# A cross-attention and feed-forward layer on one core: the normalised x loaded transposed instead of transposed on TensorE

**Profiler page.** The page is one execution under the profiler, slowest core; times in us unless marked ns, Lnnn a source line. Parts: engine busy times, 40 slices in busy tenths (PEclk is TensorE's granted clock), DMA queues, the critical chain, the costliest instruction groups (busy, mean ns, idle before and its releaser), DMA issues.

```text
span 415.0 us, 12941 instructions
## 1 busy us (share of the span) xinstructions
PE 397.9 (96%) x4330; PEld 344.5 (83%) x4330; DVE 376.1 (91%) x889; ACT 333.2 (80%) x691; POOL 273.9 (66%) x429
## 2 busy tenths in 40 slices
PE   8898899999999999999999999999999999998993
PEld 4566799888988898888988999888988999886772
DVE  6968989999999999999999999999999999987677
ACT  2468888888888888888888888888888888888841
POOL 5684788888886666776666666776666666733311
PEclk9999999999999999999999999999999999999999
DMA  8676678887676656666766466666666556554001
GB/s 273 191 163 158 164 165 213 213 213 191 164 185 160 145 129 159 166 167 150 173 147 144 102 162 165 168 168 164 159 145 144 143 134 152 143 142 99 28 28 51
DMA packets 131938, 63.59 MB, mean 153 GB/s; under 512 B 39808, under 2 KB 131296, under 8 KB 131872
## 3 DMA queue, kind: packets, MB, share of 16 engines
q1 hardware_dynamic: 130576, 61.08, 59.5%
q10 hardware_dynamic: 1296, 1.68, 1.2%
HBM read 35.04 MB, written 24.81 MB: 144 GB/s over the span
## 4 chain that ended last, share of the span: by engine, by line
PE 87%; DVE 6%; issue 2%; ACT 2%; POOL 2%; DMA 1%; DVEq 0%; POOLq 0%; ACTq 0%
PE M L1143 20%; PE M L1155 13%; PE psO L1102 12%; PE M L1134 10%; PE psS L1083 9%; PE psA L1114 8%; PE M L1191 6%; PE M L1185 2%; PE psA L1127 2%; PE psA L1128 2%; PE psA L1121 2%; DVE nm L871 1%; DMA X<-in_x 1%; DVE st L879 1%; ACT ph L582 1%
## 5 line engine op out<-in xcount | busy, mean ns | idle before, releaser
L862 DVE TENSOR_TENSOR pl<-psS,ph 128x512 f16<-128x512 f32 x192 | 120.9, 643 | 19.2 <-ACT psS L584 17.7
L582 ACT ACTIVATE ph<-psS,sscale 128x512 f16<-128x512 f32 x192 | 123.8, 645 | 2.4 <-PE psS L1083 2.3
L584 ACT ACTIVATE psS<-psS,sscale 128x512 f32<-128x512 f32 x192 | 118.5, 617 | 0.0
L871 DVE TENSOR_REDUCE nm<-psA 128x8 f32<-128x616 f32 x126 | 97.8, 776 | 4.6 <-PE psA L1114 3.7
L499 POOL TENSOR_TENSOR kbd<-kth,headmask 128x616 f16<-128x616 f16 x64 | 76.6, 1218 | 2.7 <-ACT kth L569 2.5
L1102 PE MATMUL psO<-vh,ph 128*128 128x34 f16 (+1 forms) x704 | 73.2, 178 | 1.7 <-DVE pl L862 1.6
L1102 PE MATMUL psO<-vh,pl 128*128 128x34 f16 (+1 forms) x704 | 72.7, 177 | 0.0
L1102 PE MATMUL psO<-vl,ph 128*128 128x34 f16 (+1 forms) x704 | 72.6, 177 | 0.0
L481 POOL TENSOR_TENSOR vm<-vf,vmask 128x336 f32<-128x336 f32 x32 | 24.3, 759 | 70.9 <-ACT vf L606 70.5
L1102 PEld LDWEIGHTS psO<-vh,ph 128*128 128x128 f16 x704 | 61.0, 96 | 5.8 <-DVE pl L862 2.6
L1083 PE MATMUL psS<-qst,kst 128*128 128x256 f16 x352 | 63.9, 271 | 0.0
(11 more groups left out here) (139 smaller groups left out, 806.5 us busy)
## 6 DMA issues: line engine op xcount, KB each, us to landing
qst<-qt_scratch SPq DMA_DIRECT2D x32, 288.0 KB, 3.5
X<-in_x SPq DMA_DIRECT2D x32, 256.0 KB, 4.5
qt_scratch<-qh SPq DMA_DIRECT2D x64, 128.0 KB, 2.4
out<-ost SPq DMA_DIRECT2D x32, 256.0 KB, 3.1
qst<-qt_scratch SPq DMA_DIRECT2D x32, 240.0 KB, 4.4
qt_scratch<-ql SPq DMA_DIRECT2D x32, 128.0 KB, 2.6
zc<-in_zz SPq DMA_DIRECT2D x32, 90.0 KB, 4.2
qst<-mh SPq DMA_DIRECT2D x32, 88.0 KB, 2.7
```

What stands on the lines that cost most here:

```text
L582: nc.scalar.activation(ph[:, e, 0:n, :], src, ACT.Exp, scale=sscale[:, 0:1])
L584: nc.scalar.activation(src, src, ACT.Exp, scale=sscale[:, 0:1]).then_inc(ph_ready, 1)
L862: nc.vector.tensor_tensor(pl[:, e, 0:n, :], psS[e][:, 0:n * S].rearrange("p (n q) -> p n q", n=n), ph[:, e, 0:n, :], ALU.subtract).then_in ...
L871: nc.vector.tensor_reduce(nm[:, t, 8 * h:8 * h + 8].rearrange("p (g h) -> p g h", g=2), src, AX.X, ALU.max, negate=True).then_inc(max_read ...
```

**Old kernel.**

| what | before |
|---|---|
| time, median of 3 | 419.54 us (419.18 to 420.04) |
| the profiled execution, time / span | 416.78 us / 415.0 us |
| TensorE busy, share of the span | 397.9 us, 96% |
| VectorE busy | 376.1 us, 91% |
| ScalarE busy | 333.2 us, 80% |
| GpSimd busy | 273.9 us, 66% |
| chain that ended last, share of TensorE | 87% |
| of that, all transposes of x, of the outputs and of y (L1134) | 10% |
| DMA bytes, mean rate | 63.59 MB, 153 GB/s |

**Task.**

```python
def _layernorm(x, axis=-1, eps=1e-05):
    m = jnp.mean(x, axis=axis, keepdims=True)
    v = jnp.var(x, axis=axis, keepdims=True)
    return (x - m) / jnp.sqrt(v + eps)

# _L0_xattn_ref(x, z, Wq, Wkv, Wo)
Q = (x @ Wq.T).reshape(B, xN, NUM_HEADS, HEAD_DIM)
KV = (z @ Wkv.T).reshape(B, zN, 2, NUM_HEADS, HEAD_DIM)
K = KV[:, :, 0]
V = KV[:, :, 1]
attn = jnp.einsum('bqhd,bkhd->bhqk', Q, K) * SCALE
attn = jax.nn.softmax(attn, axis=-1)
O = jnp.einsum('bhqk,bkhd->bqhd', attn, V).reshape(B, xN, DIM)
return O @ Wo.T

# _L0_ffn_ref(x, Ws1, Ws2, W1, W2, Wr): routed experts count only where a weight truncates to 1
out_shared = _sq_relu(xf @ Ws1) @ Ws2
logits = xf @ Wr

# the layer
x = x + _L0_xattn_ref(_layernorm(x, axis=-1), ctx_512, ...)
x = x + _L0_ffn_ref(_layernorm(x, axis=-1), ...)
```

**Patch.** From batch 4 on, x is loaded a second time from a transposed copy in DRAM (`xt`, laid out on the host from the input), and GpSimd multiplies that by the rows' factors along the free axis (`scale_transposed`), straight into xnT. TensorE's transposes of x and ScalarE's copies of them remain for batches 0 to 3 alone. For this the factors of a batch are stored to DRAM a step ahead (`store_scales`) and loaded again as one row spread over all 128 partitions (`load_scales`). Statistics of x are taken five batches ahead, in two sets (st1, mv1, rs1). The residual is written into X in place, so yb and its copy back (`keep_y`) are gone. The stores of late keys are waited for a step later. Step 0 is written out ahead of the loop, and the order of work within a step is another on every engine. Bookkeeping increments (`stand_alone`) are dropped; lines that only drop one are mostly left out below. The written-out step 0 is left out too.

```diff
     def call(s):
-        step(*(s + n for n in (3, 2, 1, 0, -1, -2, -3)))
+        step(*(s + n for n in (5, 3, 2, 1, 0, -1, -2, -3)))
     for s in range(first, last):
...
+    rs_d = nc.dram_tensor("rs_scratch", (2, S), FP32, kind="Internal").ap()
...
+            def load_xt(b):
+                sp.dma_start(xT[:, b.k % 3, :, :], xt_d[:, b.k, :, :]).then_inc(xt_in[b.k % 3], DMA)
+
+            def store_scales(b):
+                sp.wait_ge(rs_ready, b.at(1, 1) - FIRST_XT)
+                if b.k >= FIRST_XT + 2:
+                    sp.wait_ge(rs_in[b.par], scales_of(b) - DMA)
+                sp.dma_start(rs_d[b.par].rearrange("(p t) -> p t", p=P), rs1[:, b.par, :]).then_inc(rs_stored[b.par], DMA)
+
+            def load_scales(b):
+                sp.wait_ge(rs_stored[b.par], scales_of(b))
+                if b.k >= FIRST_XT + 2:
+                    sp.wait_ge(xnT_ready, (b - 2).at(1, 1))
+                sp.dma_start(rsb[:, b.par, :], rs_d[b.par:b.par + 1, :].to_broadcast([P, S])).then_inc(rs_in[b.par], DMA)
+
             def store_q(b, part, n):
...
+            def step(w, l, a, m, c, d, f, g):
                 if m.exists:
-                    if (c - 1).exists:
-                        sp.wait_ge(s_done, (c - 1).at(6, 6))
+                    sp.wait_ge(s_done, (c - 1).at(6, 6))
+                    if (m - 2).exists:
                         sp.wait_ge(kst_in[m.par], (m - 2).at2(4 * DMA))
                         sp.wait_ge(m_in[m.par], (m - 2).at2(DMA))
                     load_kst(m)
                     sp.wait_ge(qt_stored[m.par], m.at2(PARTS * DMA))
                     stack_q(m)
-                nx = l + 1
-                if nx.exists and (nx - 2).exists:
-                    sp.wait_ge(x_in[nx.par], (nx - 2).at2(DMA))
-                    load_x(nx)
-                if a.exists and (a - 2).exists:
-                    sp.wait_ge(v_done, (a - 2).at(1, 1))
-                    sp.dma_start(zc[:, a.par, :], zz_d[:, bass.ds(a.index(), 1), :].rearrange("p b c -> p (b c)")
-                                 ).then_inc(zc_in[a.par], DMA)
-                if g.exists:
-                    store_output(g)
-                if isinstance(c.i, int) and 1 <= c.k <= LATE:
-                    for n in range(PARTS):
-                        store_keys(c.k, n)
+                if l.exists:
+                    load_scales(l)
+                if (w - 1).exists:
+                    store_scales(w - 1)
                 if a.exists:
                     sp.wait_ge(qh_ready, a.at(1, 1))
                     store_q(a, qh, 0)
                     store_q(a, qh, 2)
...
-            schedule(sp, step, 0, NB)
+                if 1 <= c.k <= LATE + 1:
+
+                    sp.wait_ge(kt_stored, c.k * PARTS * DMA)
+                if 1 <= c.k <= LATE:
+                    for n in range(PARTS):
+                        store_keys(c.k, n)
+                nx = w + 1
+                if nx.exists:
+                    sp.wait_ge(x_in[nx.par], (nx - 2).at2(DMA))
+                    load_x(nx)
+                if a.exists:
+                    sp.wait_ge(v_done, (a - 2).at(1, 1))
+                    sp.dma_start(zc[:, a.par, :], zz_d[:, a.k, :]).then_inc(zc_in[a.par], DMA)
+                if g.exists:
+                    store_output(g)
+                if w.exists:
+                    sp.wait_ge(xnT_ready, (w - 3).at(1, 1))
+                    load_xt(w)
+
+            schedule(sp, step, 1, NB)
...
+            def row_scales(b):
+
+                pool.wait_ge(stats1, b.at(2, 2))
+                pool.wait_ge(scale1, (b - 1).at(2, 2))
+                nc.gpsimd.tensor_scalar(ve1[:, :], mv1[:, b.par, :, 1], EPS, 1.0, ALU.add, ALU.mult).then_inc(scale1, 1)
+                pool.wait_ge(scale1, b.at(2, 1))
+                if b.k >= FIRST_XT + 2:
+                    pool.wait_ge(rs_stored[b.par], scales_of(b) - DMA)
+                nc.gpsimd.tensor_tensor(rs1[:, b.par, :], ve1[:, :], mhalf[:, :], ALU.pow).then_inc(scale1, 1)
+                pool.wait_ge(scale1, b.at(2, 2))
+                pool.sem_inc(rs_ready, 1)
+
+            def scale_transposed(b):
+                pool.wait_ge(xt_in[b.k % 3], ((b.k - FIRST_XT) // 3 + 1) * DMA)
+                pool.wait_ge(rs_in[b.par], scales_of(b))
+                pool.wait_ge(q_done, (b - 1).at(1, 1))
+                halves = lambda t: t.rearrange("p k (t q) -> p k t q", t=2)
+                nc.gpsimd.tensor_tensor(halves(xnT[:, :, :]), halves(xT[:, b.k % 3, :, :]),
+                                        rsb[:, b.par, :].rearrange("p (q t) -> p t q", t=2).unsqueeze(1).to_broadcast([P, 2, 2, P]),
+                                        ALU.mult).then_inc(xnT_ready, 1)
 
...
-            def step(l, a, m, c, d, f, g):
+            diagonal_keys(Batch(0, 3))
+            scale_x(Batch(0, 3))
+            row_scales(Batch(0, 4))
+            row_scales(Batch(0, 5))
+            split_v(Batch(0, 1))
+            split_keys(1)
+
+            def step(w, l, a, m, c, d, f, g):
                 if f.exists:
                     scale_y(f)
                 if l.exists:
-                    diagonal_keys(l)
-                    scale_x(l)
-                if f.exists:
-                    keep_y(f)
+                    scale_transposed(l)
+                if w.exists:
+                    row_scales(w)
                 if m.exists:
                     split_v(m)
-                if isinstance(c.i, int) and c.k < LATE:
+                if l.exists:
+                    diagonal_keys(l)
+                if c.k < LATE:
                     split_keys(c.k + 1)
 
-            schedule(pool, step, 0, NB)
...
             def x_statistics(l):
                 dve.wait_ge(x_in[l.par], l.at2(DMA))
                 row_statistics(l, lambda j: X[:, bass.ds(l.index() * 2 + j, 1), :].rearrange("p a c -> p (a c)"),
-                               st1, ln1_step, (scale1, (l - 1).at(2, 2)))
+                               st1[:, l.par], ln1_step, (scale1, (l - 2).at(2, 2)) if (l - 2).exists else None)
 
             def x_moments(l):
-                mean_variance(l, st1, ln1_step, mv1, stats1)
+                mean_variance(l, st1[:, l.par], ln1_step, mv1[:, l.par], stats1)
 
             def y_statistics(d):
                 dve.wait_ge(y_ready, d.at(1, 1))
-                row_statistics(d, lambda j: yb[:, d.k % 4, j, :], st2, ln2_step, (scale2, (d - 1).at(3, 3)))
+                row_statistics(d, lambda j: X[:, d.index() * 2 + j, :], st2, ln2_step, (scale2, (d - 1).at(3, 3)) if (d - 1).exists else None)
...
             def residual(d, bank):
                 dve.wait_ge(attn_done, d.at(1, 1))
-                if (d - 4).exists:
-                    dve.wait_ge(y_kept, (d - 4).at(1, 1))
-                nc.vector.tensor_tensor(yb[:, d.k % 4, :, :], bank[:, 0:2 * D].rearrange("p (j c) -> p j c", j=2),
+                nc.vector.tensor_tensor(X[:, bass.ds(d.index() * 2, 2), :], bank[:, 0:2 * D].rearrange("p (j c) -> p j c", j=2),
                                         X[:, bass.ds(d.index() * 2, 2), :], ALU.add).then_inc(y_ready, 1)
...
-            def step(l, a, m, c, d, f, g):
+            maximum(b1, 2)
+            low_part(b0, 0)
+            maximum(b1, 3)
+            low_part(b0, 1)
+            x_statistics(b2 + 1)
+            q_low(b2)
+            x_moments(b2 + 1)
+            x_statistics(b2 + 2)
+            x_moments(b2 + 2)
+            maximum(b2, 0)
+            low_part(b0, 2)
+            low_part(b0, 3)
+            output_weights()
+            centre(w1r, F + NE)
+            x_statistics(b2 + 3)
+            maximum(b2, 1)
+            x_moments(b2 + 3)
+            low_part(b0, 4)
+            low_part(b0, 5)
+
+            def step(w, l, a, m, c, d, f, g):
                 if d.exists:
                     reciprocals(d)
+                    outputs(d)
                 if m.exists:
                     maximum(m, 2)
-                if d.exists:
-                    outputs(d)
+                if c.exists:
+                    low_part(c, 0)
+                    low_part(c, 1)
+                if a.exists:
+                    q_low(a)
+                if m.exists:
+                    maximum(m, 3)
+                if c.exists:
+                    low_part(c, 2)
                 if g.exists:
                     output_sums(g)
-                if opening(c):
-                    low_part(c, 0)
-                if m.exists:
-                    maximum(m, 3)
-                if c.exists and not opening(c):
-                    low_part(c, 0)
-                if c.exists:
-                    low_part(c, 1)
-                if l.exists:
-                    x_statistics(l)
-                if a.exists:
-                    q_low(a)
-                if l.exists:
-                    x_moments(l)
+                if w.exists:
+                    x_statistics(w)
                 if a.exists:
                     maximum(a, 0)
                 if c.exists:
```

(219 more changed lines are left out.)

59 lines of the change are left out of this document (12 added, 47 removed).

**Forecast.** The prediction took TensorE to bound the kernel, with VectorE the nearest other limit. It summed 419.5 - 12.3 (transposes) + 2 (waits) + 1 (opening) to about 410 us, 8 times in 10 between 405 and 416.

**Outcome.** The edit cost 1.5% of the run time.

The changed kernel takes 423.98 us (median of 5 executions, 422.86 to 428.69) against 419.18 us for the kernel before (median of 5): a ratio of 1.0148, 95% interval 1.0079 to 1.0218. The change makes the kernel slower by about 1.5% (1.1% by the two medians). The profiled execution took 427.15 us, so its stalls are somewhat larger than the usual ones. An execution more than 1.5% above the fastest of its kernel is left out of every ratio; that is one execution in each of two experiments, named there.

What follows compares the result with a forecast made beforehand.

Steps and rivals of the forecast that it cites:

- TensorE sets the pace, and four transposes, 0.44 us together, leave 28 steps: Middle stretch: TensorE sets the 11.66 us step; without four transposes of x it takes 11.22 us, saving 12.3 us over 28.
- The 2 us that the prediction set aside for such waits: In the loop: VectorE, at 11.05 us a step, leaves 0.17 us to spare, so waits with TensorE give back some 2 us.
- GpSimd, said to stay below 70%: In the loop: GpSimd loses the copy of y and stays below 70%, so its product with transposed x costs nothing.
- The added transfers cost nothing: In the loop: second x, factors and their spread fit a DMA two thirds busy, asked for a step or more ahead.
- The rival named for a slower kernel: In each step: late diagonal keys on GpSimd or scores moved earlier stall TensorE 0.7 us, about 425 us; slower: chance 0.11.
- The opening's 1 us, for 0.5 MB more: Opening: it carries 0.5 MB more and may lose about 1 us.

**Why the prediction was wrong.**

The prediction was 410 us, faster; the kernel became slower, 424 us. The main cause is the store to memory of the factors by which the rows of x are scaled, 8 bytes from each of 128 partitions in every step. (With the load that reads the stored row back and spreads it over all 128 partitions, it is the factors' trip through memory.) It holds up the transfers issued behind it. One of them writes a batch's row maxima into the stacked queries (the spread of the maxima); it then lands too late for the scores, which need it. With that store widened to 512 bytes a partition (as many pieces, and the load of the factors still reads what was stored), the kernel took 409.75 us against 423.98, and TensorE's wait for the maxima fell from 14.4 to 1.9 us in the profiled executions.

- **TensorE sets the pace, and four transposes, 0.44 us together, leave 28 steps: right in kind.** The undisturbed step fell from 11.655 to 11.30 us, 0.355 us. The remaining 0.085 us are nearly all seen in the chain: the eight products of the output projection take 1.81 us at their new place instead of 1.73. No waits between TensorE and VectorE were needed to explain it. The 2 us that the prediction set aside for such waits and the 27 x 0.085 = 2.3 us given back agree in size by luck. With the factors kept out of memory and the second x still loaded, the kernel took 409.2 us, so the rest of the forecast of 410 held. GpSimd, said to stay below 70%, was busy 72% and 69% of the two middle stretches before, and 67% and 66% after; it was no limit.
- **The added transfers cost nothing, because the DMA is two thirds busy and "all of them are asked for a step or more ahead": the step that failed.** The prediction asked whether the added transfers themselves come in time. They do, as far as TensorE shows. It put at nothing what they do to the transfers queued behind them, which have less time: the spread of the maxima went from 2.7 to 4.2 us in the median, and to 5.6 us or more in the stalls on the chain that ended last. TensorE waited 14.4 us for it in the profiled execution. After the longest wait, 4.2 us, its granted clock was 0.56 of full over 6 us, and that one step took 18.15 us instead of 11.30.
- **Which transfer.** With the second x (x loaded once more, transposed) left out, 256 KB a step, but with the factors' trip through memory, the kernel took 416.6 us; with the second x and without the factors' trip 409.2 us. So without the small trip the large load costs nothing, and the small trip costs without the large load; but with the load beside it the trip costs about twice as much (424.0 us), and why was not measured.
- **Which part of the trip.** Small store without the load that spreads the stored row: 412.5 us. Both, with memory of their own: 418.0 us. Small store and a load that reads the stored row, as in the change: 424.0 us. Wide store and load, with memory of their own or shared: 409.5 and 409.8 us. So the load costs nothing measurable beside a wide store; beside a small one it costs 5.5 us, and 6 us more when it reads the same memory. Why the two sharpen each other was not measured. Between the small and the wide store the width of the pieces differs, and with it the bytes and the place: the small ones lie side by side in 1 KB, the wide ones in 64 KB. Which of these counts was not tried apart.
- **The rival named for a slower kernel was not it, though its 425 us is close to the 424 measured; that is luck.** It had the diagonal keys late on GpSimd, or the scores late at the step's start, by 0.7 us in each step. The scores were late, but nine times and by up to 4.2 us, and because of the transfers: with the traffic nearly gone the same order took 409.7 us, and the old order with the added traffic, read by nobody, took 444.3 us. TensorE has no wait for the diagonal keys among its listed waits.
- **The opening's 1 us, for 0.5 MB more:** by the starts of ScalarE's copies of the outputs, the second step began 0.4 us later than before, and then came a step of 16.12 us whose chain holds a spread of the maxima that took 8.29 us. With the wide store the same step took 11.24 us. But in the profiled execution with the added traffic nearly gone, a spread of the maxima took 7.39 us in the opening and held its first step to 15.83 us, so the cause of the stall in the opening stays open.

The Trainium skill, "DMA: Bandwidth & Descriptors", section "Specifications", gives 512 bytes as the least size of a transfer at full rate and says that below it the DMA engine does a read-modify-write. The runs agree in that 8 bytes a piece cost and 512 do not; that a read-modify-write is what costs, or that 512 is the border, no run here shows. Small packets as such are not new: the kernel before already moved 39808 packets under 512 bytes, the one with the wide store 41152, the changed one 44736. Which kinds of them cost, no run shows.

**What to carry to other kernels.**

Price an added transfer by what is queued behind it, not only by its bytes and its own lead time: here 1 KB in 8-byte pieces, with the load that reads it back, cost 14 us, where 256 KB in long rows cost nothing by itself. Before trading engine work for a trip through memory, look at which transfer has the least time between issue and use. The busy share of the DMA alone does not tell: between 55 and 135 us, where most of the loss fell, it was 0.77 before and 1.07 after, but 0.99 with the wide store, at no loss and with more moved (228 GB/s instead of 195). If a few bytes a partition must be stored, widening each piece, even with bytes that nobody reads, took the cost away here.

**What was not expected of the hardware.**

- A store of 1 KB in 128 pieces landed after 6.7 us in the median, later than any other transfer in the loop, and took the query stores behind it from 2.4 and 2.6 to 5.0 and 5.6 us; one of 64 KB in 128 pieces landed after 4.0 us and left them at 2.4 and 2.7 us.
- In the stretch before the longest stall the issue itself stretched: 3.96 us for one stacking transfer on SyncE, where its median is 0.51 us.
- The granted clock was 0.56 over 6 us right after TensorE had been busy for 2.78 of 7 us, and eight products took 3.41 us instead of 1.73: the step was 6.85 us longer, of which the wait itself was 4.2 us.
